# First attention pass of an adaLN block: heads in pairs in two row halves of the array, instead of one at a time over all rows

### What does this kernel compute?

```python
mod = (_silu(L0_c) @ L0_wmod).reshape(L0_c.shape[0], 6, 1, -1)
sa, ca, ga, sb, cb, gb = (mod[:, i] for i in range(6))   # ga, gb kept at least 0.25 from 0
h = _layernorm(x, axis=-1) * (1 + ca) + sa
x = x + ga * attn(h, W_Q, W_K, W_V, W_O)                 # first pass
h = _layernorm(x, axis=-1) * (1 + cb) + sb
x = x + gb * ffn(h, ...)                                 # second pass

def attn(x, W_Q, W_K, W_V, W_O):                         # x: (16, 512, 256)
    Q, K, V = proj(W_Q), proj(W_K), proj(W_V)            # (16, 16 heads, 512, 16)
    Q, K = _apply_rope(Q, cos, sin), _apply_rope(K, cos, sin)
    scores = jnp.einsum('bhsd,bhtd->bhst', Q, K) / jnp.sqrt(jnp.float32(D_K))
    scores = jnp.where(causal[None, None], scores, -jnp.inf)
    attn = jax.nn.softmax(scores, axis=-1)
    out = jnp.einsum('bhst,bhtd->bhsd', attn, V)
    return jnp.einsum('bsd,ed->bse', out.transpose(0, 2, 1, 3).reshape(B, S, D_MODEL), W_O)
```

### Which lines change?

- The stack of a head takes 64 rows (row 4d + r), the maximum its last. Heads h and h + 4 of a group of 8 lie in the lower and the upper half of the rows of the same slot of `q_st` and `k_st`, and a unit issues their matmuls in turn, each into a bank of its own.
- A batch has 22 steps of two units. The two banks of each kind of scores hold the two heads of a step, so a step waits for both reductions (both exponentials) of the step before. The masks, up to four, come after all score matmuls of the step.
- `q_st` and `k_st` are three rotating sets of four slots instead of 16 heads; a restack is 6 transfers for 8 heads.
- The weighted values of 8 heads go to two banks. Projections, transposes, maxima and the output share the two last banks; the output is written to them two token tiles at a time.
- Five stages instead of three: the norm of batch b + 2, the projections of b + 1, the scores of b, the outputs of b - 1, and division, output projection and residual of b - 2. The rounds go from -2 to 17 instead of -1 to 16.
- The pieces on VectorE, ScalarE and GpSimd are the same ones, at other steps; two of them are wider (output times gate and residual at 128 x 512, twice a batch, instead of 128 x 256, four times).

```diff
...
-KS_ROWS = P - 1
-M_ROW = P - 1
+HALF = P // 2
+KS_ROWS = HALF - 1
 Q_PARTS, K_PARTS = (0, 0, 1), (0, 1, 0)
...
-STEPS = HG * UNITS
-LAG = UNITS + 6
-PROBS_AT = [sum(4 * (S - k * P) for k in range(kb)) for kb in range(NT + 1)]
-PROBS = PROBS_AT[NT]
+PAIRS = HG // 2
+STEPS = PAIRS * UNITS
+LAG = UNITS + 4
+PROBS = 2 * 4 * S + 2 * 4 * 3 * P
+SLOTS = 3
...
+def five_stages(eng, a_round):
+
+
+    for b in range(-2, B + 2):
+        a_round(b, *(0 <= b + n < B for n in (2, 1, 0, -1, -2)))
...
-    q_st, k_st = sb("q_st", [P, H, S], F32R), sb("k_st", [P, H, S], F32R)
-    v_aug = sb("v_aug", [P, 2, NT, H, 2 * DK])
+    q_st, k_st = sb("q_st", [P, 4 * SLOTS, S], F32R), sb("k_st", [P, 4 * SLOTS, S], F32R)
+    v_aug = sb("v_aug", [P, 3, NT, H, 2 * DK])
...
-    S_BANK, ST_BANK, PV_BANK, A_BANK, V_BANK = 0, 2, 4, 5, 7
-
-
-    STATS, NORM, X_T, QKV, E_T, W_OUT = 3, 7, 9, 14, 26, 39
-    DIVIDE, SPLIT = (11, 12, 13, 14, 31, 33, 35, 36), (16, 37)
...
+    S_BANK, ST_BANK, PV_BANK, A_BANK = 0, 2, 4, 6
+
+
+    QK, V, E_T, W_OUT, X_T = (2, 4, 6, 8), (3, 5, 7, 9), (10, 11, 13, 14), (18, 19), (20, 21)
+    MAX_ROWS = (UNITS + 1, 1)
+    STATS, COMBINE, NORM = (10, 13), 14, (17, 18)
+    DIVIDE_LATE, DIVIDE_EARLY = (13, 17, 20, 21), (2, 4, 8, 10)
+    SPLIT, KEEP = (2, 12), (6, 16)
+    VALUES = (4, 8, 10, 11)
...
+    def values_at(b, s, scores, output):
+
+        for bb, live, t in ((b, scores, s), (b - 1, output, s + STEPS)):
+            for pair in range(PAIRS):
+                for kb in range(NT):
+                    if live and t == LAG + UNITS * pair + VALUES[kb]:
+                        yield bb, pair, kb
+
+    def slot(b, pair):
+        return 4 * ((PAIRS * b + pair) % SLOTS)
+
+    def probs_at(kb, h, u):
...
+            def restack(b, pair):
+
+                first = slot(b, pair)
                 for r in range(PRODUCTS):
-                    for st, parts, blk in ((q_st, Q_PARTS, g // 2), (k_st, K_PARTS, ND + g // 2)):
-                        sp.dma_start(st[r:P:8, heads, :].bitcast(F32),
-                                     (e_hi, e_lo)[parts[r]][rows, blk, :].bitcast(F32)).then_inc(stacked[g].sem, 16)
+                    for st, parts, blk in ((q_st, Q_PARTS, pair), (k_st, K_PARTS, ND + pair)):
+                        sp.dma_start(st[r:P:4, first:first + 4, :].bitcast(F32),
+                                     (e_hi, e_lo)[parts[r]][:, blk, :].bitcast(F32)).then_inc(stacked[pair].sem, 16)
...
+                        pair, (width, h, heads) = s // UNITS, UNIT[s % UNITS]
+                        for u in range(2):
+                            dve.wait_ge(score_done.sem, score_done.at(b, 2 * s + u + 1))
+                            first = 8 * pair + 4 * u + h
+                            dve.tensor_reduce(neg_max[:, width - 1, first:first + heads],
+                                              ps[:, S_BANK + u, 0:heads * width * P]
+                                              .rearrange("p (h n) -> p h n", h=heads), AX.X, ALU.max,
+                                              negate=True).then_inc(max_done.sem, 1)
+                    if output and s in KEEP:
+                        pair = KEEP.index(s)
+                        dve.wait_ge(pv_done.sem, pv_done.at(b - 1, NT * (pair + 1)))
+                        for u in range(2):
+                            dve.tensor_copy(o_raw[:, 2 * pair + u, :], ps[:, PV_BANK + u, :]).then_inc(o_kept.sem, 1)
...
+                        for u in range(2):
+                            act.wait_ge(score_t_done.sem, score_t_done.at(bb, 2 * n + u + 1))
+                            first = probs_at(kb, h, u)
+                            act.activation(probs[:, first:first + heads * width * P],
+                                           ps[:, ST_BANK + u, 0:heads * width * P], ACT.Exp, scale=SCALE) \
+                                .then_inc(exp_done.sem, 1)
...
             def unit_scores(b, s):
 
-                g, (width, h, heads) = s // UNITS, UNIT[s % UNITS]
+                pair, (width, h, heads) = s // UNITS, UNIT[s % UNITS]
                 if s % UNITS == 0:
-                    pe.wait_ge(stacked[g].sem, stacked[g].at(b, RESTACKS))
-                pe.wait_ge(max_done.sem, max_done.at(b, s - 1))
+                    pe.wait_ge(stacked[pair].sem, stacked[pair].at(b, RESTACKS))
+                pe.wait_ge(max_done.sem, max_done.at(b, 2 * s))
                 n, qb = width * P, width - 1
-                dst = ps[:, S_BANK + s % 2, 0:heads * n]
                 for k in range(heads):
-                    pe.matmul(dst[:, k * n:(k + 1) * n], q_st[0:KS_ROWS, 4 * g + h + k, qb * P:n],
-                              k_st[0:KS_ROWS, 4 * g + h + k, 0:n], start=k == 0, stop=False)
-                masked(dst, width, heads, qb * P, 0).then_inc(score_done.sem, 1)
+                    for u in range(2):
+                        rows, at = slice(HALF * u, HALF * u + KS_ROWS), slot(b, pair) + h + k
+                        pe.matmul(ps[:, S_BANK + u, k * n:(k + 1) * n], q_st[rows, at, qb * P:n],
+                                  k_st[rows, at, 0:n], start=k == 0, stop=False)
 
             def unit_scores_t(b, n):
 
-                g, (width, h, heads) = n // UNITS, UNIT[n % UNITS]
+                pair, (width, h, heads) = n // UNITS, UNIT[n % UNITS]
                 if n % UNITS == 0:
-                    pe.wait_ge(max_in[g].sem, max_in[g].at(b, 16))
-                pe.wait_ge(exp_done.sem, exp_done.at(b, n - 1))
+                    pe.wait_ge(max_in[pair].sem, max_in[pair].at(b, 32))
+                pe.wait_ge(exp_done.sem, exp_done.at(b, 2 * n))
                 cols, kb = width * P, NT - width
-                dst = ps[:, ST_BANK + n % 2, 0:heads * cols]
                 for k in range(heads):
-                    pe.matmul(dst[:, k * cols:(k + 1) * cols],
-                              k_st[0:M_ROW + 1, 4 * g + h + k, kb * P:(kb + 1) * P],
-                              q_st[0:M_ROW + 1, 4 * g + h + k, kb * P:S], start=k == 0, stop=False)
-                masked(dst, width, heads, 0, 1).then_inc(score_t_done.sem, 1)
-
...
-                pe.wait_ge(exp_done.sem, exp_done.at(b, UNITS * g + LAST_UNIT[kb] + 1))
+                    for u in range(2):
+                        rows, at = slice(HALF * u, HALF * (u + 1)), slot(b, pair) + h + k
+                        pe.matmul(ps[:, ST_BANK + u, k * cols:(k + 1) * cols], k_st[rows, at, kb * P:(kb + 1) * P],
+                                  q_st[rows, at, kb * P:S], start=k == 0, stop=False)
+
+            def masks(s, n):
+                if s is not None:
+                    width, h, heads = UNIT[s % UNITS]
+                    for u in range(2):
+                        masked(ps[:, S_BANK + u, 0:heads * width * P], heads, width, (width - 1) * P, 0) \
+                            .then_inc(score_done.sem, 1)
+                if n is not None:
+                    width, h, heads = UNIT[n % UNITS]
+                    for u in range(2):
+                        masked(ps[:, ST_BANK + u, 0:heads * width * P], heads, width, 0, 1) \
+                            .then_inc(score_t_done.sem, 1)
+
+            def weighted_values(b, pair, kb):
+                pe.wait_ge(exp_done.sem, exp_done.at(b, 2 * (UNITS * pair + LAST_UNIT[kb] + 1)))
                 if kb == 0:
-                    pe.wait_ge(o_kept.sem, o_kept.at(b, g))
+                    pe.wait_ge(o_kept.sem, o_kept.at(b, 2 * pair))
                 width = S - kb * P
-                for j in range(4):
-                    first = PROBS_AT[kb] + j * width
-                    last = pe.matmul(ps[32 * j:32 * j + 32, PV_BANK, kb * P:S], v_aug[:, par, kb, 4 * g + j, :],
-                                     probs[:, first:first + width], start=kb == 0, stop=kb == NT - 1)
+                for u in range(2):
+                    for j in range(4):
+                        first = probs_at(kb, j, u)
+                        last = pe.matmul(ps[32 * j:32 * j + 32, PV_BANK + u, kb * P:S],
+                                         v_aug[:, b % 3, kb, 8 * pair + 4 * u + j, :],
+                                         probs[:, first:first + width], start=kb == 0, stop=kb == NT - 1)
                 last.then_inc(pv_done.sem, 1)
 
...
+            def a_round(b, ahead, inputs, scores, output, final):
+                if b >= 3:
+                    pe.wait_ge(proj_done.sem, proj_done.at(b - 3, 2))
+                for s in range(STEPS):
+                    unit = transposed_unit(b, s, scores, output)
+                    if scores:
+                        unit_scores(b, s)
+                    if unit:
+                        unit_scores_t(*unit)
+                    masks(s if scores else None, unit[1] if unit else None)
+                    if scores and s == MAX_ROWS[0]:
+                        if inputs:
+                            pe.wait_ge(e_lo_done.sem, e_lo_done.at(b + 1, 1))
+                        max_rows(b, 0, A_BANK + 1)
```

(109 more changed lines are left out.)

355 lines of the change are left out of this document (145 added, 210 removed).

### What did one profiled run look like?

The page is one execution under the profiler, slowest core; times in us unless marked ns, Lnnn a source line. Parts: engine busy times, 40 slices in busy tenths (PEclk is TensorE's granted clock), DMA queues, the critical chain, the costliest instruction groups (busy, mean ns, idle before and its releaser), DMA issues.

```text
span 2389.4 us, 38552 instructions
## 1 busy us (share of the span) xinstructions
PE 2032.9 (85%) x14332; PEld 1399.2 (59%) x14332; DVE 1553.3 (65%) x3206; ACT 1107.2 (46%) x2162; POOL 729.0 (31%) x764
## 2 busy tenths in 40 slices
PE   3799999999999999998038789899888989998886
PEld 2566656666566665665025566666666666666654
DVE  4567777776776777765445666667666676676542
ACT  0344454454554445445034555545555455565432
POOL 2112222222222222211110243434444443343345
PEclk8799999999999999999555798989989898898988
DMA  2233333333333333332333444554334345543221
GB/s 59 63 92 100 93 95 91 89 82 80 95 83 97 101 97 94 88 89 55 77 96 94 103 104 105 122 122 115 90 88 112 99 110 122 122 120 84 57 57 38
DMA packets 206026, 219.84 MB, mean 92 GB/s; under 512 B 38968, under 2 KB 145848, under 8 KB 205840
## 3 DMA queue, kind: packets, MB, share of 16 engines
q1 hardware_dynamic: 196880, 208.47, 34.8%
q10 hardware_dynamic: 8960, 8.91, 1.3%
HBM read 56.25 MB, written 25.26 MB: 34 GB/s over the span
## 4 chain that ended last, share of the span: by engine, by line
PE 32%; DVE 9%; ACT 4%; issue 3%; POOL 1%; DMA 1%; SPq 0%; POOLq 0%; ACTq 0%; DVEq 0%
PE ps L1447 12%; PE ps L91 10%; PE ps L1349 3%; PE ps L1335 3%; DVE shared L1001 3%; PE ps L1319 2%; ACT hn L1115 2%; DVE neg_max L1050 2%; PE ps L1299 1%; PE ps L1414 1%; DVE shared L1073 1%; DVE acc L1042 1%; DVE xf L963 1%; ACT scaled L1206 1%; ACT probs L1166 1%
## 5 line engine op out<-in xcount | busy, mean ns | idle before, releaser
L346 DVE TENSOR_REDUCE neg_max<-ps 128x1 f32<-128x512 f32 (+3 forms) x704 | 441.2, 632 | 296.5 <-PE ps L479 292.0
L418 ACT ACTIVATE probs<-ps 128x512 f32<-128x512 f32 (+1 forms) x704 | 387.5, 559 | 498.9 <-PE ps L479 483.7
L479 PE MATMUL ps<-mask_b,ident_b 128*128 128x128 bf16 (+2 forms) x1408 | 362.4, 257 | 0.0
L504 PE MATMUL ps<-q_st,k_st 128*128 128x512 f32 (+3 forms) x1024 | 342.1, 386 | 3.4 <-DMA q_st<-neg_max_t 2.4
L491 PE MATMUL ps<-k_st,q_st 127*128 127x512 f32 (+3 forms) x1024 | 331.9, 376 | 15.2 <-DMA k_st<-e_hi 8.1
L491 PEld LDWEIGHTS ps<-k_st,q_st 127*128 127x128 f32 x1024 | 178.1, 197 | 116.3 <-DVE neg_max L346 72.7
L1447 PE MATMUL ps<-we_hi,h_hi 128*128 128x512 f32 x512 | 238.8, 466 | 6.7 <-DVE acc L1042 5.7
L1248 POOL TENSOR_TENSOR res<-res,scaled 128x256 f32<-128x256 f32 x192 | 143.2, 746 | 309.3 <-ACT scaled L1206 300.1
L1166 ACT ACTIVATE probs<-ps 128x512 f32<-128x512 f32 x256 | 138.9, 594 | 198.5 <-PE ps L1335 197.6
L479 PEld LDWEIGHTS ps<-mask_b,ident_b 128*128 128x128 bf16 x1408 | 137.3, 98 | 156.2 <-issue 87.7
L1447 PE MATMUL ps<-we_lo,h_hi 128*128 128x512 f32 x512 | 215.8, 421 | 0.0
(11 more groups left out here) (193 smaller groups left out, 4145.2 us busy)
## 6 DMA issues: line engine op xcount, KB each, us to landing
q_st<-e_hi SPq DMA_DIRECT2D x128, 128.0 KB, 2.6
k_st<-e_hi SPq DMA_DIRECT2D x128, 128.0 KB, 2.7
q_stage<-q_hi SPq DMA_DIRECT2D x64, 256.0 KB, 3.9
k_stage<-t_hi SPq DMA_DIRECT2D x64, 256.0 KB, 6.2
shared<-shared SPq DMA_DIRECT2D x128, 128.0 KB, 3.7
x_in<-in_L_attn_x_dram ACTq DMA_DIRECT2D x16, 512.0 KB, 3.9
k_st<-e_lo SPq DMA_DIRECT2D x64, 128.0 KB, 2.8
q_st<-e_lo SPq DMA_DIRECT2D x64, 128.0 KB, 2.8
```

Of the source, the lines that this page charges most:

```text
L346: dve.tensor_reduce(neg_max[:, width - 1, 4 * g + h:4 * g + h + heads], ps[:, S_BANK + s % 2, 0:heads * width * P] .rearrange("p (h n) -> ...
L418: act.activation(probs[:, first:first + heads * width * P], ps[:, ST_BANK + n % 2, 0:heads * width * P], ACT.Exp, scale=SCALE) \
L479: return pe.matmul(dst.rearrange("p (h n) -> p h n", h=heads)[:, :, first:first + P], ident_b[:, :], mask_b[:, which:which + 1, :].broadca ...
L504: pe.matmul(dst[:, k * cols:(k + 1) * cols], k_st[0:M_ROW + 1, 4 * g + h + k, kb * P:(kb + 1) * P], q_st[0:M_ROW + 1, 4 * g + h + k, kb * ...
```

### How fast was the old version?

| | |
|---|---|
| time, median of 3 runs | 2390.73 us (2388.15 to 2391.42) |
| profiled execution | 2391.25 us, span 2389.4 us |
| mean granted TensorE clock | 0.905 |
| busy: TensorE, VectorE, ScalarE, GpSimd | 85%, 65%, 46%, 31% |
| stretch 480 to 545 us: TensorE, VectorE, ScalarE, GpSimd busy | 61.24, 47.37, 31.82, 16.04 of 65 us |
| same stretch: granted clock | 1.00 |

### What did the forecast say?

TensorE bounded the first pass; after the change, a loop of 20.9 us, reductions of 27.6 and uneven work of 8 and 6.5 make 63 us a batch, 53 us less over 16, about 12 given back: 2350 us, range 2240 to 2450.

### Did it help?

Run time went down by 1.4%.

| | before | after |
|---|---|---|
| time, median | 2389.44 us (4 runs, 2387.89 to 2391.42) | 2356.32 us (4 runs, 2349.60 to 2359.31) |
| ratio to before | 1 | 0.9858, 95% interval 0.9839 to 0.9877 |
| profiled execution: its time, span, mean granted clock | 2391.25, 2389.4 us, 0.905 | 2359.31, 2357.5 us, 0.877 |

The kernel became 33 us faster, 1.4%. The forecast was 2350 us.

The account below looks back on a forecast made before the run.

Parts of the forecast that it names:

- TensorE set the pace of the first pass before: First pass, roughly the first 1,120 us: TensorE slices at 9 or more, VectorE at 6 or 7; one batch 66.3 us.
- Half-height pairs overlap, also at 512 columns, and save about 10 us of TensorE's work: Score products: 64-row products of 128 columns cost 0.08 instead of 0.14 us; wide pairs expected to overlap too, about 10 us a batch.
- The price that the forecast put on pairs without overlap: If 64-row pairs of 512 columns run one after the other: 0.39 us a step, 8.6 us a batch, kernel near 2488 us.
- A new loop of 0.95 us in each of 22 steps: First pass, one score bank per half: products wait for both reductions of the step before; 20.9 us a batch.
- the 0.2 that were guessed: Estimated us that the transposed pair, standing in between, adds to the old loop of 0.77 us.
- the one old turn that the forecast was read from: Kernel before: reduction ends 531.04, product starts 531.21, mask 531.55, next reduction 531.81; 0.77 us.
- A batch of 63 us against 66.3: First pass: loop and reductions 48.5 us plus 8 and 6.5 us of other work; 3.3 us less, 53 us over 16 batches.
- the 14.5 that were guessed: Estimates of 8 us for projections and weighted values outlasting reductions, 6.5 us for VectorE rotations, reciprocals and copies outlasting the loop's gap.
- Only reductions in the loop: First pass: the loop named was reductions, next products, masks, next reductions, at some 0.95 us; no exponentials' loop was named.
- the forecast's sum: A batch: loop 20.9 us and reductions 27.6 us make 48.5, with 8 and 6.5 us for uneven other work, 63 us.
- Filling and draining cost 12 us: Ends of the first pass: two more rounds of filling and draining give back about 12 us.
- a chance of 0.06: Whole kernel: chance given to the same time, beside 0.58 for faster and 0.36 for slower.

### Why the prediction came out right, and where its steps were off

The main cause: two heads in the two row halves of the array multiply at the same time. TensorE's busy time fell from 61.3 to 52.5 us a batch, and with the overlap taken away alone, both heads of a pair on the same 64 rows, the changed kernel took 2581.9 instead of 2356.3 us. Of the 8.8 us only 4.1 reached the batch, since the two PSUM banks in turns, which let the next scores start while the last were still being read, were given up for it. TensorE's score matmuls waited 65.0 us in 500 for VectorE's row maxima (the reductions), against 1.7 us before. Putting only those waits into the kernel before cost 172 us (2561.7 instead of 2389.4). Shortening reductions and exponentials gave 132 us in the changed kernel (2224.1) but 59 us in the kernel before (2330.4), and then a batch of the two differed by 8.6 us (52.8 and 61.4). Another 28 us went where the pass fills and drains. 16 x 4.1 = 66, less 28, less 5 us of the second pass, which took 1230.5 to 1246.2 us in the kernels profiled here without being edited, is the 32 us between the spans.

- **TensorE set the pace of the first pass before.** In the main right: with reductions and exponentials cut short there, it was busy 97% of the time, and a batch went from 65.0 only to 61.4 us. But reductions were not free behind their two banks: short ones alone took 47 us off, as much as off the changed kernel (50 us).
- **Half-height pairs overlap, also at 512 columns, and save about 10 us of TensorE's work.** Right: 8.8 us of busy time, which is a soft measure (the same matmuls of the kernel before count 61.3 us a batch, and 66.9 us once it has only one bank at a time). A pair of 384 and a pair of 512 columns reach the masks in 0.67 us, and in 1.02 us when both heads share their rows. The Trainium skill, TensorEngine Tiling (Array Packing), section Key Properties, says that different tiles can load weights and multiply in parallel. The trace agrees: the two matmuls of that pair of 384 columns start 0.003 us apart, and 0.28 us apart on shared rows. The price that the forecast put on pairs without overlap, 0.39 us a step and a kernel of 2488 us, came with no working and was too low: that kernel took 2581.9 us.
- **A new loop of 0.95 us in each of 22 steps: reductions end, next scores, masks, next reductions.** Only partly right. One turn read out took 0.99 us from the end of two reductions to the next reduction, but it met the forecast by luck: the transposed pair takes 0.38 us of it and not the 0.2 that were guessed, and the scores start 0.05 us after the reductions and not 0.17 as in the one old turn that the forecast was read from. Nor does the loop hold every step: in 171 of 336 turns the scores start right behind the reductions, with a median of 1.18 us, and in the others TensorE is kept by other work or other waits. So a sum that lets the loop and all of the reductions' time pass one after the other in each step describes about half of the steps.
- **A batch of 63 us against 66.3, 3.3 us less, 53 us in all.** The direction and the order of size held, and the estimate was a little low: 61.5 us against 66.3 from 480 to 980 us, and over all 16 batches 61.0 against 65.0, 65.5 us in all. Taken literally, the loop and the reductions make 22 x 0.99 + 26.1 = 47.9 us and leave 13 us for the late pieces (projections, weighted values and other work of VectorE that outlast the loop), instead of the 14.5 that were guessed; but that rest is a difference and was not measured by itself.
- **Only reductions in the loop.** Incomplete. The exponentials have the same loop through their own banks, and its waits grow as soon as the reductions get shorter, from 0.5 to 13.8 us in 500. By the forecast's sum, short reductions should have taken their whole 12.7 us off a batch; they took 3.4 (50 us in all), and only with short exponentials too did the batch lose 8.2 us (132 us in all). The sum met the time although it named only one of the two loops, and in part by luck.
- **Filling and draining cost 12 us.** Mis-sized: 28 us. The first reduction starts 7.4 us later, and the last residual follows the last reduction after 58.4 instead of 37.5 us. The forecast counted two more rounds, but not that the transposed scores trail by 15 of 22 steps (68% of a batch) instead of 17 of 44 (39%). After the last reduction they run on alone to 1093.1 us, 34.8 us behind it, against 13.9 before (1130.3 and 1116.4). That is 20.9 us, all of the longer tail. Two things make it up: 15 steps of two units each are 30 units where there were 17, and a unit takes 1.16 us instead of 0.82 (34.8 / 30 and 13.9 / 17). In that tail each step waits for the exponentials (start, duration, wait):

```profile
1070.92 0.50 PE L558 MATMUL ps<-q_st,k_st 64*128 64x512 f32 x2 [0.60 <-ACT probs L453]
...
1071.68 1.08 ACT L453 ACTIVATE probs<-ps 128x512 f32<-128x512 f32 x2 [0.81 <-PE ps L532]
1072.81 0.49 PE L558 MATMUL ps<-q_st,k_st 64*128 64x512 f32 x2 [1.18 <-ACT probs L453]
```

  One step takes 1.89 us there, of which the products and their masks take 0.7.
- **The clock.** The forecast did not speak of it, so it stood at nothing. The mean granted clock from 120 to 1000 us fell from 0.99 to 0.95. With matmuls put into the three steps ahead of the output projection, where TensorE has little but pairs of scores, it was 0.97 and the kernel took 2343.9 us, about 12 us less; the runs of the two kernels overlap, so the size is rough.

The smaller batch saving that was forecast and the smaller cost of the ends lie on opposite sides, 12 us too little gain and 16 us too little loss, and so the total came closer than its two terms. That is luck as well. The chances were not in keeping with the forecast either: 2350 us is 1.7% under the kernel before and the measured 2356.3 us 1.4%, and if less than 2% counts as the same time, both are the case that was given a chance of 0.06, against 0.58 for faster.

What stays open: how the 226 us of the run without overlap split between longer pairs and the lower clock; and how much of the 132 us is the loops themselves, how much is VectorE and ScalarE being free earlier for their other pieces, and how much is the granted clock, which from 120 to 920 us stood at 0.99 with both short and at 0.95 in the changed kernel.

### What carries over to other kernels?

When matmuls get shorter by packing the array, count the banks again: pairing takes both banks that had let the next product start early, and the length of the reductions and exponentials then stands in many of the steps (here about half), not beside them. Price the loop from several turns in the trace, once for each engine that empties a bank, and look for the second loop behind the first. And when steps get longer and fewer, count how much work each lag between stages holds, here 30 units instead of 17: it is done alone at the end, at the pace of its own loop.

### What did the runs show of the hardware?

- A pair of half-height products takes hardly longer than one full-height product. At full clock and in the flow of other work, a transposed pair reaches its masks in 0.29 us at 384 columns and in 0.33 at 512 (medians of 116 and 103 pairs of the first pass), and one full-height transposed product of the kernel before in 0.26 and 0.32 us (248 and 232 products). Behind an idle array, in the tail, pairs took longer: 0.37 us at 384 columns and 0.43 at 512. Below, a pair in the flow, one in the tail, and a product of the kernel before, each with its masks. The Trainium skill, TensorEngine Tiling (Array Packing), section Key Properties, says that a change of the tiling mode drains the engine. No run here took the change of mode away alone. The difference of 0.01 to 0.03 us between pairs and products in the flow leaves little room for such a cost there, and that the 0.1 us of the tail are this cost is not shown.

```profile
502.16 0.34 PE L558 MATMUL ps<-q_st,k_st 64*128 64x384 f32 x2
502.42 0.51 PE L532 MATMUL ps<-mask_b,ident_b 128*128 128x256 bf16 x4
...
1082.92 0.44 PE L558 MATMUL ps<-q_st,k_st 64*128 64x384 f32 x2 [0.96 <-ACT probs L453]
1083.29 0.28 PE L532 MATMUL ps<-mask_b,ident_b 128*128 128x128 bf16 x2
```

```profile
1077.46 0.42 PE L504 MATMUL ps<-q_st,k_st 128*128 128x384 f32 x1
1077.73 0.23 PE L479 MATMUL ps<-mask_b,ident_b 128*128 128x128 bf16 x1
```

- In three kernels with nearly the same busy share of TensorE the mean granted clock differed. The kernel before with one bank was busy 89% from 120 to 1000 us at a clock of 1.00; the changed kernel 86% at 0.95; the changed kernel with both heads on the same rows 90% at 0.89. Windows of these three, in this order:

```profile
120.00:1000.00 880.00, 785.43 (x5294) 488.87 (x5294) 562.44 (x1066) 385.70 (x722) 184.64 (x167) 1.00 0.30 80
```

```profile
120.00:1000.00 880.00, 757.34 (x6335) 465.42 (x6333) 658.07 (x1260) 425.94 (x854) 221.04 (x177) 0.95 0.34 95
```

```profile
120.00:1000.00 880.00, 787.84 (x5203) 510.89 (x5201) 548.21 (x1050) 351.79 (x701) 180.97 (x145) 0.89 0.29 79
```

  In the changed kernel the clock goes to the lower level, 1.2 of 2.4 GHz, in one stretch of nearly every batch (twelve stretches from 240 to 980 us), behind steps with little beside half-height pairs; the same pair just ahead of the fall and behind it:

```profile
488.53 0.44 PE L545 MATMUL ps<-k_st,q_st 63*128 63x384 f32 x2 [0.37 <-DVE neg_max L372]
...
490.53 0.69 PE L545 MATMUL ps<-k_st,q_st 63*128 63x384 f32 x2 [0.94 <-DVE neg_max L372]
```

  Why the three kernels differ was not tested.
